# A four-layer graph network on one core: one phase before the first gather, and wider steps in one layer's weighted sums

**Profile.** The page is one execution under the profiler, slowest core; times in us unless marked ns, Lnnn a source line. Parts: engine busy times, 40 slices in busy tenths (PEclk is TensorE's granted clock), DMA queues, the critical chain, the costliest instruction groups (busy, mean ns, idle before and its releaser), DMA issues. The chain is left out here.

```text
span 10955.0 us, 100838 instructions
## 1 busy us (share of the span) xinstructions
PE 4345.9 (40%) x23880; PEld 2592.7 (24%) x23880; DVE 6308.8 (58%) x15298; ACT 2813.3 (26%) x5842; POOL 7843.6 (72%) x7620
## 2 busy tenths in 40 slices
PE   2556773000233233310001899999991111111142
PEld 2445552000222222210001333333330111111121
DVE  7998883063455555527973899999981111111154
ACT  0001221041011010112760666666660000000043
POOL 3777777767677777775987777777757777777726
PEclk9999999999999999999999999999995555555575
DMA  6623443142222222232651222222211111111154
GB/s 244 194 28 88 110 111 61 22 142 72 64 66 63 68 66 63 66 142 85 237 209 34 35 41 41 39 40 39 39 33 25 36 37 34 37 37 37 33 188 139
DMA packets 797993, 862.30 MB, mean 79 GB/s; under 512 B 570324, under 2 KB 682717, under 8 KB 781051
## 3 DMA queue, kind: packets, MB, share of 16 engines
q1 hardware_dynamic: 532106, 481.66, 15.1%
q0 software_dynamic: 231360, 145.15, 7.7%
q10 hardware_dynamic: 34320, 233.60, 5.8%
HBM read 472.16 MB, written 399.63 MB: 80 GB/s over the span
## 5 line engine op out<-in xcount | busy, mean ns | idle before, releaser
L505 POOL DMA_INDIRECT net_g_st<-tab,net_g_ix x1568 | 1648.0, 1051 | 521.0 <-issue 497.5
L505 POOL DMA_INDIRECT sort_g_st<-table_rows,sort_g_ix x1568 | 1479.5, 944 | 636.6 <-issue 510.3
L1245 POOL DMA_INDIRECT perm<-pm_buf,pm_ix x1568 | 1520.6, 970 | 526.9 <-issue 496.3
L505 POOL DMA_INDIRECT z_g_st<-tabB,z_g_ix x1568 | 1481.6, 945 | 513.1 <-issue 499.2
L1485 DVE TENSOR_TENSOR net_pr<-net_pp,net_hk 128x1024 f32<-128x1024 f32 x1176 | 1412.7, 1214 | 179.7 <-PE net_pp L1591 109.5
L1882 DVE TENSOR_TENSOR_SCAN z_a<-keep_s,z_a 128x28 f32<-128x28 f32 x1760 | 317.9, 259 | 1602.7 <-DMA z_a<-fill_s 1602.6
L452 PE MATMUL pm_rk_look<-pm_rk_run_sb,pm_rk_oh_hi_t 98*128 98x128 f32 x1568 | 571.4, 488 | 1170.3 <-DVE pm_rk_before L409 1155.1
L1906 PE MATMUL z_pz<-ident,z_g_st 128*128 128x128 f32 x784 | 235.4, 399 | 1797.9 <-DMA z_g_st<-tabB,z_g_ix 1797.9
L1591 PE MATMUL net_pp<-net_fT,wall 32*128 32x512 f32 x4704 | 896.7, 643 | 32.1 <-DVE net_pr L1485 30.1
L1600 PE MATMUL net_py<-net_pr,sel 128*32 128x512 f32 x4704 | 765.5, 613 | 0.7 <-ACT net_o L1741 0.7
L452 PEld LDWEIGHTS pm_rk_look<-pm_rk_run_sb,pm_rk_oh_hi_t 98*128 98x128 f32 x1568 | 411.3, 323 | 1250.8 <-DVE pm_rk_before L409 1249.2
(11 more groups left out here) (452 smaller groups left out, 11934.4 us busy)
## 6 DMA issues: line engine op xcount, KB each, us to landing
rowsS<-ws_row SPq DMA_DIRECT2D x56, 1848.0 KB
fill_d<-sort_zero ACTq DMA_DIRECT2D x17, 3136.0 KB
sort_rk_krow<-key_rows ACTq DMA_DIRECT2D x56, 896.0 KB
pm_rk_krow<-key_rows ACTq DMA_DIRECT2D x56, 896.0 KB
unpack_in<-perm SPq DMA_DIRECT2D x8, 3724.0 KB
ws_in<-perm SPq DMA_DIRECT2D x56, 532.0 KB
fill_s<-sort_zero ACTq DMA_DIRECT2D x9, 3136.0 KB
pm_in<-fill_d SPq DMA_DIRECT2D x56, 504.0 KB
```

The costliest lines, as they stand in the source:

```text
L505: g.indirect_dma_start(S.st[k][:, j, :], None, S.table, bass.IndirectOffsetOnAxis(ap=S.ix[k][:, j:j + 1], axis=0)).then_inc(S.s_rows[k], 16)
L1245: g.indirect_dma_start(out, bass.IndirectOffsetOnAxis(ap=ix[k][:, j:j + 1], axis=0), buf[k][:, j, :], None).then_inc(s_put[k], 16)
```

**Starting point.**

- median of three executions: 10984.23 us
- the profiled execution's own time: 10956.76 us
- its span: 10955.0 us
- busy: GpSimd (POOL): 7843.6 us, 72%
- busy: VectorE (DVE): 6308.8 us, 58%
- busy: TensorE (PE): 4345.9 us, 40%
- busy: ScalarE (ACT): 2813.3 us, 26%
- `setup`, `load_keys`, `table0`: 0 to about 126 us
- `sort_and_gather`: 126 to about 2127 us
- `first_places`: 2129 to about 2272 us
- `weighted_sums` of layer one: 2310 to 2526 us
- `weighted_sums` of layer two: 5093 to about 5688 us

**Task.**

```python
# N = 12500 nodes, E = 200000 edges (sorted by dst), D = 32
h = jnp.maximum(_layernorm(x, axis=-1), 0.0)
x = x + L0(h, attn_w, src, dst)          # touched by the change, below
h = jnp.maximum(_layernorm(x, axis=-1), 0.0)
x = x + L1(h, edge_index, w, fc_w, fc_b, bias)   # 4 heads of attention, sums over src
...                                      # L2: a network on every edge; L3: two products with batch norms

def L0(h, attn_w, src, dst):
    s_src = h @ attn_w[:d]
    s_dst = h @ attn_w[d:]
    e = s_src[src] + s_dst[dst]
    e = jnp.where(e >= 0, e, LEAKY_SLOPE * e)
    m = jax.ops.segment_max(e, dst, num_segments=N)
    ex = jnp.exp(e - m[dst])
    denom = jax.ops.segment_sum(ex, dst, num_segments=N)
    alpha = ex / denom[dst]
    return jax.ops.segment_sum(h[src] * alpha[:, None], dst, num_segments=N)
```

**Patch.** Three parts. (1) `setup` now also computes the layer norm and the first table; the copies of the three edge attributes, the key work (`Keys`) and the segment places (`Places`) are moved into `sort_and_gather`, beside the gathers. `load_keys` and `table0` are gone as phases, and `first_places` keeps only its DMAs. (2) The zeroing goes in pieces of 1568 values per partition, where it was 6272. (3) `weighted_sums` has four input buffers where it had two (in both layers), its carry is an addition that reads a zero from PSUM where it was a copy, and layer one takes steps of 56 columns with the 33 sums split over two scans.

```diff
 def setup(nc, K):
-                copy(K.emb[0:E * 10]..., K.in_emb...)      # and vec, nrm
+                sp.wait_ge(s_tab, 1)
+                sp.dma_start(K.table0..., tab[:]...).then_inc(s_out, 16)
                 sp.wait_ge(s_copy, n)
+                sp.wait_ge(s_out, 16)
             @block.scalar
-                act.wait_ge(s_const, 4)                    # X and H zeroed first
+                act.dma_start(K.X[0:96, :], ...)           # at once; the rest after a memset of 32 rows
+                act.dma_start(aw[:], K.in_aw.partition_broadcast(P)).then_inc(s_w, 16)
             @block.vector
+                v.wait_ge(s_x, 48)
+                st.step(v.tensor_reduce(mean[:], X, AX.X, ALU.add))
...
+                st.step(v.tensor_tensor(H, H, wide(rstd), ALU.mult))
+                R = tab[:, :, 0:D]
+                st.step(v.tensor_scalar(R, H, 0.0, None, ALU.max))
+                for s, out in ((0, tab[:, :, D]), (1, K.b0[:])):
+                    st.step(v.tensor_tensor(prod[:], R, w, ALU.mult))
+                    st.step(v.tensor_reduce(out, prod[:], AX.X, ALU.add))
+                    if s == 0:
+                        v.sem_inc(s_tab, 1)                # before: after both, and a copy of H into tab
-def load_keys(nc, K):
-def table0(nc, K):
+class Keys:     # the same work as load_keys, in methods; scalar() also copies emb, vec, nrm
+class Places:   # the same work as first_places had on VectorE and TensorE
 def sort_and_gather(nc, K):
-        ZW = 6272
+        ZW = 1568
             @block.vector
+                keys.vector(v)
                 v.memset(zero[:], 0.0).then_inc(s_z, 1)
                 hs.vector_start(v)
...
+                v.wait_ge(keys.s_out, 16 * 5)
                 hd.vector_start(v)
...
                 rk.vector(v)
+                places.vector(v)
             @block.scalar
+                keys.scalar(act)
                 act.wait_ge(s_z, 1)
...
                 hd.store(act)
+                places.scalar(act)
+                keys.stored(act)
                 rk.scalar(act)
 def first_places(nc, K, b):
-                g.wait_ge(s_fill, 1)                       # after VectorE's places
                 for c in range(NC_):
                     g.indirect_dma_start(K.fill_d1, ...)
 def weighted_sums(nc, K, name, O, rows, Win, ex, W, out):
-    CH, WO, F1, NBUF = SG, W * (D + 1), D + 1, 4
+    CH, WO, F1, NBUF = SG if W == HEADS else 2 * SG, W * (D + 1), D + 1, 4
+    runs = [(w * F1, (w + 1) * F1) for w in range(W)] if W == HEADS else [(0, F1 // 2 + 1), (F1 // 2 + 1, F1)]
+    KF = runs[0][1]
-        inp = [ph.sb(f"in{k}", [P, CH, Win]) for k in range(2)]
+        inp = [ph.sb(f"in{j}", [P, CH, Win]) for j in range(NBUF)]
-        keep = [ph.ps(f"keep{k}", [P, F1, CH + 1]) for k in range(2)]
+        keep = [ph.ps(f"keep{k}", [P, KF, CH + 1]) for k in range(2)]
-                g.sem_inc(s_terms, 2 * per)
+                g.sem_inc(s_terms, NBUF * per)
-                        st.did(v.tensor_copy(acc[j][:, :, 0], acc[j - 1][:, :, CH]))
                         v.wait_ge(s_keep, t + 1)
+                        st.did(v.tensor_tensor(acc[j][:, :, 0], acc[j - 1][:, :, CH], keep[k][:, 0, 0:1].to_broadcast([P, WO]), ALU.add))
-                        for w in range(W):
-                            x = acc[j][:, w * F1:(w + 1) * F1, :]...
-                            st.did(v.tensor_tensor_scan(x, keep[k][:]..., x, 0.0, ALU.mult, ALU.add))
+                        for f0, f1 in runs:
+                            x = acc[j][:, f0:f1, :]...
+                            st.did(v.tensor_tensor_scan(x, keep[k][:, 0:f1 - f0, :]..., x, 0.0, ALU.mult, ALU.add))
```

More of the change, by code:

```diff
@@ L116, in setup @@
         padf = ph.sb("padf", [64, NPAD // 64 * 10])
-        s_const, s_copy, s_x, s_sel = ph.sem("const"), ph.sem("copy"), ph.sem("x"), ph.sem("sel")
-        with nc.Block() as block:
[L120 to L125, removed]
+        aw = ph.sb("aw", [P, 2 * D])
+        sq, prod = ph.sb("sq", [P, NC_, D]), ph.sb("prod", [P, NC_, D])
+        tab = ph.sb("tab", [P, NC_, D + 1])
+        mean, var, std, rstd = (ph.sb(x, [P, NC_]) for x in ("mean", "var", "std", "rstd"))
+        eps = ph.sb("eps", [P, 1])
+        s_const, s_copy, s_x, s_sel, s_zx, s_w, s_own, s_var, s_std, s_tab, s_out = (
+            ph.sem(x) for x in ("const", "copy", "x", "sel", "zx", "w", "own", "var", "std", "tab", "out"))
+        rows = N // NC_
+        with nc.Block() as block:
             @block.gpsimd
@@ L164, in _ @@
                 copy(K.nrm[E:EP].rearrange("(a b) -> a b", a=64), padf[:, 0:c])
+                sp.wait_ge(s_tab, 1)
+                sp.dma_start(K.table0.rearrange("(p c) w -> p (c w)", p=P), tab[:].rearrange("p c w -> p (c w)")).then_inc(s_out, 16)
                 sp.wait_ge(s_copy, n)
+                sp.wait_ge(s_out, 16)
             @block.scalar
             def _(act):
-                act.wait_ge(s_const, 4)
-                n = 0
-                rows = N // NC_
                 xf = K.in_x.rearrange("n d -> (n d)")
-                for a, b in ((0, 112), (112, rows)):
-                    act.dma_start(K.X[a:b, :], xf[a * NC_ * D:b * NC_ * D].rearrange("(p f) -> p f", p=b - a)).then_inc(s_x, 16)
-                    n += 16
+                act.dma_start(K.X[0:96, :], xf[0:96 * NC_ * D].rearrange("(p f) -> p f", p=96)).then_inc(s_x, 16)
@@ L176, in _ @@
+                act.wait_ge(s_zx, 1)
+                act.dma_start(K.X[96:rows, :], xf[96 * NC_ * D:rows * NC_ * D].rearrange("(p f) -> p f", p=rows - 96)).then_inc(s_x, 16)
                 left = (N - rows * NC_) * D
                 act.dma_start(K.X[rows:rows + 1, 0:left], xf[rows * NC_ * D:N * D].rearrange("(p f) -> p f", p=1)).then_inc(s_x, 16)
-                act.wait_ge(s_x, n + 16)
-def load_keys(nc, K):
[L184 to L207, removed]
@@ L209, in _ @@
+                act.dma_start(aw[:], K.in_aw.partition_broadcast(P)).then_inc(s_w, 16)
+                act.wait_ge(s_var, 1)
+                act.activation(std[:], var[:], ACT.Sqrt, bias=eps[:, 0:1], scale=1.0 / D).then_inc(s_std, 1)
             @block.vector
@@ L221, in _ @@
[L221 to L244, removed]
+                left = (N - rows * NC_) * D
@@ new lines, in _, with wide @@
+                v.memset(K.X[96:P, left:], 0.0).then_inc(s_zx, 1)
+                v.memset(padi[:], N).then_inc(s_const, 1)
+                v.memset(padf[:], 1.0).then_inc(s_const, 1)
+                st.did(v.memset(K.H[:, NC_:, :], 0.0))
+                st.did(v.memset(eps[:], LN_EPS))
+                X = K.X[:].rearrange("p (c d) -> p c d", d=D)
+                H = K.H[:, 0:NC_, :]
+                def wide(a):
+                    return a[:].unsqueeze(2).to_broadcast([P, NC_, D])
+                v.wait_ge(s_x, 48)
@@ new lines, in _ @@
+                v.wait_ge(s_zx, 1)
+                st.step(v.tensor_reduce(mean[:], X, AX.X, ALU.add))
+                st.step(v.tensor_scalar(mean[:], mean[:], 1.0 / D, None, ALU.mult))
+                st.step(v.tensor_tensor(H, X, wide(mean), ALU.subtract))
+                st.step(v.tensor_tensor(sq[:], H, H, ALU.mult))
+                st.step(v.tensor_reduce(var[:], sq[:], AX.X, ALU.add))
+                v.sem_inc(s_var, 1)
+                v.wait_ge(s_std, 1)
+                st.step(v.reciprocal(rstd[:], std[:]))
@@ new lines, with __init__, scalar, stored @@
+class Keys:
+    def __init__(self, nc, K, ph, hi_f, kT, hT, pt):
+        self.nc, self.K, self.ph, self.hi_f, self.kT, self.hT, self.pt = nc, K, ph, hi_f, kT, hT, pt
+        self.ki = ph.sb("ki", [P, 2, EC], I32)
+        self.t = ph.sb("t", [P, EC], I32)
+        self.prev, self.prev_f = ph.sb("prev", [P, 1], I32), ph.sb("prev_f", [P, 1])
+        self.s_in, self.s_own, self.s_tr, self.s_ev, self.s_out, self.s_m = (ph.sem(f"k_{x}") for x in ("in", "own", "tr", "ev", "out", "m"))
+    def scalar(self, act):
+        S, K = self, self.K
+        act.dma_start(S.ki[:, 0, :], K.src.rearrange("(p c) -> p c", p=P)).then_inc(S.s_in, 16)
+        act.dma_start(S.ki[:, 1, :], K.dst.rearrange("(p c) -> p c", p=P)).then_inc(S.s_in, 16)
+        act.wait_ge(S.s_m, 1)
+        act.dma_start(S.prev[1:P, :], K.dst.rearrange("(p c) -> p c", p=P)[0:P - 1, EC - 1:EC],
+                      allow_slow_non_contiguous=True).then_inc(S.s_in, 16)
+        act.dma_start(K.emb[0:E * 10].rearrange("(a b) -> a b", a=128), K.in_emb.rearrange("e w -> (e w)").rearrange("(a b) -> a b", a=128)).then_inc(S.s_out, 16)
+        act.dma_start(K.vec[0:E * 3].rearrange("(a b) -> a b", a=64), K.in_vec.rearrange("e w -> (e w)").rearrange("(a b) -> a b", a=64)).then_inc(S.s_out, 16)
+        act.dma_start(K.nrm[0:E].rearrange("(a b) -> a b", a=64), K.in_nrm.rearrange("(a b) -> a b", a=64)).then_inc(S.s_out, 16)
+        act.wait_ge(S.s_ev, 28)
+        act.dma_start(K.key_rows.rearrange("(b c p) -> c b p", c=112, p=P), S.kT).then_inc(S.s_out, 16)
```

(168 more changed lines are left out.)

230 lines of the change are left out of this document (13 added, 217 removed).

**Effect.** Change in run time: -1.2%.

The changed kernel takes 10864.33 us, the median of four executions (10837.97 to 10866.32), beside 10989.01 us for the kernel before (10982.67 to 10997.06). The ratio is 0.9881, with a 95% interval from 0.9869 to 0.9892. The medians are 124.7 us apart. The profiled executions have spans of 10955.0 and 10836.3 us, 118.7 us apart.

A forecast was written before the change was run, and what follows sets the result against it. Up to layer two, GpSimd's indirect DMAs and the phases in front of them were taken to set the time. Start 78, places 8 and layer one's sums 30, less 8 given back, made 108 us: 10984 to 10876 us, between 10848 and 10912.

The forecast's parts named there:

- Nothing stands before the layer norm but the load of X, which I estimate to land at 12 us: Start of the kernel: X lands at 12 us, the table is stored near 39 us, the first gather starts near 50 us.
- 78 us less for the start: Start to first gather: the first gather, issued at 128.86 us before, starts near 50 us, which is 78 us less.
- The passes for b0 then hide beside the store: End of the start: once the table is stored near 39 us, the passes for b0 run beside that store.
- gets some 45 us more: Gathers: VectorE, busy 1494 of 2017 us, takes some 45 us of moved work, free while the gathers bound the phase.
- 8 us given back by the gathers: Gathers: moved work holds some of GpSimd's descriptors back and the copies compete for DMA, so 8 us are lost.
- The scatters' place indices lie ready when their phase starts: Places: ready indices save the 4.5 us before the scatters begin and about 4 us of stalls, 8 us together.
- The DMA engines are 83% busy at 241 GB/s, so they bound it next, at perhaps 300 GB/s or more: Layer one's weighted sums: four buffers hide 51.5 us of load waits, then DMA bounds the stage, with pieces twice as long.
- 30 us less for layer one's sums: Layer one's weighted sums: the stage takes 186 us for 216, which is 30 us less.
- Fill and drain grow by 8 us.: Layer one's weighted sums: fill and drain of the stage grow by 8 us.
- Layer two's sums are GpSimd's own time and stay.: Layer two's weighted sums: GpSimd's own time sets them, so no change was forecast.
- The way to the other side: Gathers: copies and zeroing DMAs stretch the pitch to 1.36 us, costing 141 us, giving 11010 us; slower was given 0.02.

**Why the prediction came near the time, with two of its terms wrong.**

The change makes the kernel 124.7 us faster (ratio 0.9881) for two reasons of nearly equal weight. The gathers, which GpSimd issues at 1.27 us each and which bound everything up to layer one's softmax, start at 65.7 us and not at 128.9. And the weighted sums of layer one take 158 us and not 216. With the old sums put back alone, the kernel was 64.3 us faster than before, and its sums took 215.1 us. The prediction gave 108 us.

- **"Nothing stands before the layer norm but the load of X, which I estimate to land at 12 us"; 78 us less for the start.** This step failed in its size: the start gave 63.2 us. X landed at 26.8 us, and these 14.8 us are the whole shortfall; the chain from the layer norm to the table's store fell from 36.2 to 27.6 us, as forecast. The slow load came with the change: the kernel before cut X at partition 112, the change cuts it at 96, and the rest is 31 partitions, which move at 26 GB/s, with the 16 DMA engines 6% busy, as one engine alone would show: 31 partitions of 12544 bytes take 15 us. With that load cut into 16 and 15 partitions, the layer norm started at 14.7 us and the first gather at 54.0.
- **"The passes for b0 then hide beside the store".** They did not: they end at 61.3 us, the store lands at 59.7, and the passes close the phase. It cost the sum nothing: from the store's issue to the first gather it takes 11.3 us, where it took 8.8 before, but the forecast had left 11 us, from 39 to 50.
- **What the start's gain consists of.** The prediction gave no share to the copies of the edge attributes, and before the experiment I held them for the smaller part. With them put back into the first phase, the first gather came at 98.6 us. So 33 us come from the copies, because the slow load of X moved mostly after them, and 30 us from the rest: the keys' phase is gone (36 us, from 47.9 to 83.9 before) and the way from the layer norm to the first gather is 6 us shorter, while X landed 12 us later than the first phase ended before. The two shares hold for this order and this load.
- **VectorE "gets some 45 us more", which costs nothing; 8 us given back by the gathers.** The mechanism was right. VectorE ended the places at about 1749 us, 310 us before the last gather. The gathers took 4.3 us more. Nine of them were held by the moved work. At the head, beside VectorE's 0.98 us casts and shifts for the keys and a comparison of 1.79 us, seven took 1.6 to 2.2 us in place of 0.94, which adds 5.5 us; from the eighth on they took 0.94 us again while the copies still kept the DMA engines 98% busy, so it was not the copies. At 1737 us, beside the two scans of 3.42 us for the places, two took 3.95 and 3.15 us, which adds 5.2 us. The gaps between the gathers were 6.3 us shorter in sum (504.0 and 510.3 us), and what shortened them stays open.
- **The scatters' place indices lie ready when their phase starts: 8 us less.** They saved 8.4 us: the scatters start 3.8 us sooner in their phase, and run 4.5 us shorter from the first to the last.
- **"The DMA engines are 83% busy at 241 GB/s, so they bound it next, at perhaps 300 GB/s or more"; 30 us less for layer one's sums.** This step failed: the sums gave 58.1 us. The stage's middle ran at 366 GB/s with GpSimd busy for 110.00 of 110 us, so GpSimd's own work bounds it now, at 5.0 us for 56 columns. Before, the pace was the round trip of a load through two buffers, 4.55 us from its issue to its use and 2.7 us of work for two steps. Four buffers with steps of 28 columns gave 179.7 us; steps of 56 columns with two buffers gave 196.7 us; both gave 158.0. Of the 57.1 us between old and new sums, the buffers bring 38.7 when they come second and the width 21.7 when it comes second, so neither is enough alone. What makes the width pay was not told apart: it doubles the length of the pieces, halves the number of transfers and of waits between engines, and takes work off ScalarE (one mask of 17 sums for 56 columns, 0.94 us).
- **"Fill and drain grow by 8 us."** From GpSimd's last operation to the next phase it takes 12.7 us after and 10.1 us before, and the first multiply starts 4.9 us into the stage and not 4.3. That is 3 us, not 8.
- **"Layer two's sums are GpSimd's own time and stay."** They fell by 3.3 us, from 601.4 to 598.1 us. The cause is the carry and not the two further buffers: with only the copy put back they took 602.0 us. A copy from memory to memory on VectorE that starts beside a multiply of GpSimd lasts until the multiply ends; in layer one the first such copy put VectorE 4.75 us behind, and the stage took 5.6 us more. The Trainium skill, page "SBUF — State Buffer", section "SBUF: two separate sides", describes a pair of ports shared by VectorE and GpSimd, which whichever starts first holds for its whole instruction while the other waits. The trace agrees: 4.75 us for a copy that starts just behind a multiply of 4.85 us, and 0.21 us for the addition with an operand in PSUM.
- **The way to the other side**, a gathers' pitch stretched from 1.27 to 1.36 us by the copies and four times as many zeroing DMAs. It did not come about: the pitch stayed at 1.27 us (1993.5 us over 1568). The zeroing ran until 542 us in place of 429, and the gathers did not feel it.

The two missed terms pulled against each other: the start gave 15 us less than forecast, the sums of layer one 28 us more. The smaller terms give the rest: the gathers cost 4 us less than was given back, layer two gave 3 us, and the network's stage and the others took 10. So the forecast of 108 us is off by 17 us only from the medians and by 11 from the profiled executions, and that is luck and no credit to either of the two.

**What to carry to other kernels.**

A loop over a few buffers has a round trip: from the release of a buffer to the use of what is loaded into it. If that and the work on it, divided by the number of buffers, is more than the busiest engine's step, try more buffers, even where the DMA engines are shown 90% busy, as here. When a tensor is loaded in pieces, look at the number of partitions of each piece: a remainder of 31 made one small load the longest of all, while a second cut at 112 did away with that. When work is moved beside a stage with slack, the gain is the time that it stood in front, and what it competes with must be read anew.

**What the runs showed of the hardware.**

- A load of 31 partitions (0.39 MB) moved at 26 GB/s with the DMA engines 6% busy; loads of 16 and 15 partitions of the same data left no such tail.
- The same pieces of 3696 bytes, loaded and stored together, moved at 260 GB/s with a DMA share of 0.90 in the kernel before and at 313 GB/s with 0.93 once four loads could be under way. Pieces of 7392 bytes moved at 366 GB/s with 0.96. The share of 0.90 did not tell how much more the engines could carry.
- A VectorE copy of 33 values per partition took 4.75 us beside a GpSimd multiply of 4.85 us, and 0.2 us with nothing beside it. An addition of the same size with an operand in PSUM took 0.21 us beside such a multiply.
- An indirect DMA of GpSimd, 0.94 us otherwise, took 1.6 to 1.7 us beside VectorE's casts and shifts of 128 x 1568 int32 values, 2.2 us beside a comparison of 1.79 us with both inputs in SBUF, and 3.95 and 3.15 us beside scans of 3.42 us with both inputs in SBUF.
